# Attention: the mix of probabilities and values is issued ahead of a unit's two scores

## The chip, the core and the metric

The kernel runs on one core of one Trainium2 chip. A core has TensorE (PE in the profile, with its weight loads as PEld), VectorE (DVE), ScalarE (ACT), GpSimd (POOL), and SyncE (SP), which here only issues DMAs. Each engine works through its own instructions in the order written, and semaphores order the engines against each other. The metric is the device time of the whole program in microseconds, the median of repeated runs.

## The reference

Two layers, each an attention-like stage and a feed-forward stage with a residual and a layer norm. The change lies in the softmax attention of the second layer:

```
q = _split(lora_linear(x, Wq, bq, Bq, Aq))
k = _split(lora_linear(x, Wk, bk, Bk, Ak))
v = _split(lora_linear(x, Wv, bv, Bv, Av))
scores = jnp.einsum('bhqd,bhkd->bhqk', q, k) * SCALE
attn = jax.nn.softmax(scores, axis=-1)
out = jnp.einsum('bhqk,bhkd->bhqd', attn, v)
return lora_linear(out, Wo, bo, Bo, Ao)
```

There are 4 batches of 1024 tokens and 16 heads of 32 channels.

## The kernel before, in words

**Steps, halves, units.** Attention runs in 16 steps, numbered n = 4b + g below: batch b (0 to 3), group g of four heads (0 to 3). A step has two halves of 512 queries, and a half 16 units. Unit e (0 to 31 in a step) takes one tile of 128 keys for two of the four heads, so a tile of keys (kt) takes two units, an even one and an odd one. The code for batch 0 and batch 3 is written out, batches 1 and 2 share one loop body.

**What PE issues in a unit, in order** (`body` of the tensor block, from L2189):
- `score`, twice (L2107): keys by queries into `att_score_ps`, which has two banks, one for each of the two scores. A score waits until ACT has read the score before last, the one that used its bank (`exp_made`).
- one or two tiles of `max_scores` (L2090, two matmuls each): the scores of the *next* step, of which DVE takes the row maximum (L1944). Two banks again: tile t waits for the reduction of tile t-2.
- filler, by a plan (`fill_plan`): matmuls of the q and k projections (L2056), of v (L2066) and of the output projection (L2075), 12 for a tile, all through the one bank `att_fill_ps`. The first matmul of a filler tile waits until DVE or ACT has read the tile before it.
- in the units of `MIX_UNITS`, the mix: `weigh` (L2120), probabilities by values for four heads, in 32 columns of the array each. Within a half these are units 4 (two key tiles), 6, 8, 10, 12, 14 (one each). The mix of key tile kt waits for the exponentials of all units up to the odd unit just before the mixing unit.

**The other engines.** ACT makes the exponential of each score (L1846), copies finished q and k tiles (L1818, L1828), and in unit 29 scales the turned row maxima of the next step (L1863) and sends them off by two DMAs (L1856), ahead of and behind that unit's exponentials. POOL adds the probabilities over the key tiles (L1742, L1746), and then what else falls due; `sum_pooled` (L2136) waits for those sums in the unit after a half's end. PE turns the row maxima (`turn_maxes`, L2097) ahead of unit 29's scores, and the first score of the next step waits until their DMAs have landed.

**Where filler lies.** In steps 0, 1, 2, 5, 6, 9, 10, 13 and 14 units 27 to 31 have no filler, and only unit 27 has a tile of maxima. Steps 4, 8 and 12 put a whole output tile (12 matmuls) into unit 28, steps 3, 7 and 11 tiles of v into units 27 to 30. Step 15, the last, has no maxima at all and no filler before unit 23. Elsewhere an odd unit has mostly two tiles of maxima and an even one one, with 0 to 12 filler matmuls. Of the even units that mix (without 4 and 20, and without 28 and 30), 35 have the one maxima tile and no filler, 12 one filler matmul, 10 two.

Of the kernel before, what the change touches and what calls it, by code (L numbers as in the profile page):

```python
# [26 lines left out]
def need(eng, sem, value):  # L27

    if isinstance(value, int) and value <= 0:
        return  # L30
    eng.wait_ge(sem, value)
# [1367 lines left out]
def attention_phase(nc, x_in, x_out, ident, ones, w_hi, w_lo, bias_cols, biases, inverse, exp_scale, out_scale, x_tok, turned,  # L1399
# [20 lines left out]
    HALF_UNITS = KEY_TILES * G_HEADS // PAIR  # L1420
# [10 lines left out]
    M_FIRST, M_END = (3, 4, 5, 4), 28  # L1431
    R_UNIT = 29
    MIX_UNITS = {4: (0, 1), 6: (2,), 8: (3,), 10: (4,), 12: (5,), 14: (6,)}
    TURN_UNITS = {1: (0, 1, 2, 3), 2: (4, 5), 3: (6, 7)}
    PRODUCTS = 3 * KT
    SQUARE = 32

    def is_last(b):
        return isinstance(b, int) and b == BATCH - 1

    def is_first(b):
        return isinstance(b, int) and b == 0

    def max_tiles(g, e):

        units = range(M_FIRST[g], M_END)
        odd = [u for u in units if u % 2]
        twice = MAXES - len(units)
        double = {odd[i * len(odd) // twice] for i in range(twice)}
        counts = [(u in units) + (u in double) for u in range(UNITS)]  # L1450
        return range(sum(counts[:e]), sum(counts[:e + 1]))

    def turns(b, g, e):

        return TURN_UNITS.get(e, ()) if g == 2 and not is_last(b) else ()

    def fill_plan(b, g):
# [28 lines left out]
        for e in range(UNITS):  # L1486
            at = e % HALF_UNITS
            load[e] += 4.4 * len(MIX_UNITS.get(at, ())) + {0: 8.8, 1: 5.0, HALF_UNITS - 1: 5.0}.get(at, 0.0)
            load[e] += 2.0 * len(max_tiles(g, e)) if steps_next else 0.0
# [59 lines left out]
    with ExitStack() as stack:  # L1549
# [76 lines left out]
        def has_next(b, g):  # L1626
            return not (is_last(b) and g == GROUPS - 1)
# [410 lines left out]
        def _(pe):  # L2038
# [60 lines left out]
            def score(n, g, e, i):  # L2099
                half, kt, pair = e // HALF_UNITS, e % HALF_UNITS // 2, e % 2  # L2100
                j = PAIR * pair + i
                if e == 0 and i == 0:

                    pe.wait_ge(rows_stacked, 32 * (n + 1))

                need(pe, exp_made, n * SCORES + PAIR * e + i - 1)
                nc.tensor.matmul(score_ps[:, i], keys[:, g % 2, j, kt * P:(kt + 1) * P],  # L2107
                                 queries[:, g % 2, j, half * CHUNK:(half + 1) * CHUNK],
                                 start=True, stop=True).then_inc(scored, 1)
# [79 lines left out]
            def body(b):  # L2189

                taken = (b, 0, -1, "r", 0) if is_first(b) else (b, 0, b * GROUPS - 1, "v", 5)
                for g in range(GROUPS):
                    n = b * GROUPS + g
                    plan = fill_plan(b, g)
                    for e in range(UNITS):
                        if e == R_UNIT and has_next(b, g):
                            wait_taken(*taken)
                            turn_maxes(n + 1)
                            taken = (b, g, n, "r", 0)
                        tiles = list(max_tiles(g, e)) if has_next(b, g) else []  # L2200
                        score(n, g, e, 0)
                        score(n, g, e, 1)
                        for t in tiles[:1]:
                            max_scores(b, g, n + 1, t)
                        for t in turns(b, g, e):
                            if t >= 4:
                                pe.wait_ge(x_split, (b + 1) * 2 * KT + t - 3)
                            turn(b + 1, t, spare_bank(t))
                        taken = fill(b, g, n, plan[e][0], taken)
                        for t in tiles[1:]:  # L2210
                            max_scores(b, g, n + 1, t)
                        taken = fill(b, g, n, plan[e][1], taken)

                        half, at = e // HALF_UNITS, e % HALF_UNITS
                        for kt in MIX_UNITS.get(at, ()):
                            weigh(b, n, g, half, kt)
                        if at == HALF_UNITS - 1:
                            wait_taken(*taken)
                            sum_tile(n, half, POOLED)
                        if e == HALF_UNITS:  # L2220
                            weigh(b, n, g, 0, KEY_TILES - 1)
                            sum_tile(n, 0, KEY_TILES - 1)
                        if e == HALF_UNITS + 1:
                            sum_pooled(n, 0)
                            taken = (b, g, n, "s", 0)
                        if e == 0 and has_previous(b, g):
                            weigh(b, n - 1, (g - 1) % GROUPS, 1, KEY_TILES - 1)
                            sum_tile(n - 1, 1, KEY_TILES - 1)
                        if e == 1 and has_previous(b, g):
                            sum_pooled(n - 1, 1)  # L2230
                            taken = (b, g, n - 1, "s", 1)
# [115 lines left out]
```

## Time and profile before

| | |
|---|---|
| median of 3 runs | 2856.48 us (2853.91 to 2859.05) |
| the profiled execution | 2856.47 us, its span 2854.7 us |
| PE busy over the span | 2648.9 us (93%) |
| PEld / DVE / ACT / POOL busy | 1254.1 / 1588.3 / 1129.5 / 959.3 us |
| attention, first to last score | 1075.5 to 2332.4 us |

### The profile page before, as it was taken

To read this page: it belongs to the slowest core of one execution; us is meant where nothing else is said; L and a number is where in the kernel's file an instruction comes from. 1 tells how busy PE (TensorE), PEld (TensorE's weight loads), DVE (VectorE), ACT (ScalarE), POOL (GpSimd) and SP (SyncE) were. 2 spreads that over 40 slices of the span, in tenths; PEclk is the share of its full clock that TensorE was granted. 3 is DMA by queue.
4 is the path that set the end of the run, shared out by engine and by line. 5 is a ranking of instruction groups with operands and counts; after the bars stand their busy time and mean duration, and the time that the engine had idled before them with its cause. 6 is when DMAs were issued, how large, how long until landed. Compare 5 with 4: busy or idle time off the path is not lost. (4 is left out here: it accounts for less than half of the span.)

```text
span 2854.7 us, 36493 instructions
## 1 busy us (share of the span) xinstructions
PE 2648.9 (93%) x13043; PEld 1254.1 (44%) x13043; DVE 1588.3 (56%) x2110; ACT 1129.5 (40%) x1838; POOL 959.3 (34%) x544
## 2 busy tenths in 40 slices
PE   7999979999999699999999999998998878999998
PEld 6888855555555422232333223232322224444443
DVE  4788855444467655665566556665555522444343
ACT  2323222222222215665546645566555632222221
POOL 0000000000000116777666767568766760000000
PEclk9999989999999879999999999999999998999999
DMA  5133352100013120212122210213111201001100
GB/s 159 59 137 107 121 195 100 33 30 30 29 60 123 67 89 12 74 46 85 31 67 75 75 46 23 82 45 97 23 60 56 109 1 45 30 30 44 44 30 30
DMA packets 102448, 185.56 MB, mean 65 GB/s; under 512 B 12688, under 2 KB 25104, under 8 KB 101520
## 3 DMA queue, kind: packets, MB, share of 16 engines
q1 hardware_dynamic: 98736, 178.69, 19.1%
q10 hardware_dynamic: 3552, 4.79, 0.5%
q8 instruction: 93, 1.52, 0.2%
q14 instruction: 67, 0.55, 0.1%
HBM read 113.86 MB, written 69.34 MB: 64 GB/s over the span
## 5 line engine op out<-in xcount | busy, mean ns | idle before, releaser
L1846 ACT ACTIVATE att_probs<-att_score_ps,att_exp_scale 128x512 f32<-128x512 f32 x1024 | 644.6, 684 | 478.8 <-PE att_score_ps L2107 466.1
L1944 DVE TENSOR_REDUCE att_row_max<-att_max_ps 128x1 f32<-128x1024 f32 x512 | 608.9, 1219 | 288.3 <-PE att_max_ps L2090 287.2
L1746 POOL TENSOR_TENSOR att_prob_sums<-att_prob_sums,att_probs 128x1024 f32<-128x1024 f32 x256 | 598.9, 2356 | 50.5 <-ACT att_probs L1846 49.0
L2107 PE MATMUL att_score_ps<-att_queries,att_keys 98*128 98x512 f16 x1024 | 328.1, 389 | 54.1 <-ACT att_probs L1846 41.0
L1146 POOL TENSOR_TENSOR ffn_var_eps<-ffn_moments,ffn_eps 128x4 f32<-128x4 f32 x16 | 5.2, 325 | 1015.4 <-DVE ffn_moments L1252 1015.4
L2090 PE MATMUL att_max_ps<-att_keys,att_queries 96*128 96x512 f16 x1024 | 313.0, 395 | 25.1 <-DVE att_row_max L1944 13.7
L2120 PE MATMUL att_mix_ps<-att_probs,att_v 128*32 128x512 f32 x2048 | 270.9, 613 | 2.1 <-DVE att_z L1976 2.0
L2107 PEld LDWEIGHTS att_score_ps<-att_queries,att_keys 98*128 98x128 f16 x1024 | 80.7, 98 | 382.7 <-ACT att_probs L1846 236.7
L1742 POOL TENSOR_TENSOR att_prob_sums<-att_probs 128x1024 f32<-128x1024 f32 x64 | 149.9, 2356 | 294.0 <-ACT att_probs L1846 294.0
L1179 ACT ACTIVATE small<-ffn_gate_ps,gate_scale 128x512 f32<-128x512 f32 x96 | 66.0, 688 | 397.9 <-PE ffn_up_ps L1353 394.9
L1286 DVE TENSOR_TENSOR ffn_products<-ffn_up_ps,ffn_products 128x512 f32<-128x512 f32 x88 | 60.7, 690 | 260.5 <-ACT ffn_products L1179 260.5
L1289 DVE SCALAR_TENSOR_TENSOR small<-ffn_up_ps,up_scale,small 128x512 f32<-128x512 f32 x96 | 71.9, 749 | 220.8 <-ACT small L1179 220.2
L1179 ACT ACTIVATE ffn_products<-ffn_gate_ps 128x512 f32<-128x512 f32 x88 | 52.5, 597 | 348.8 <-PE ffn_up_ps L1353 348.8
L2056 PE MATMUL att_fill_ps<-turned,kept 128*128 128x512 f16 x672 | 176.4, 379 | 10.3 <-DVE att_sums_turned L1955 10.3
L1353 PE MATMUL ffn_gate_ps<-turned,w_gate_up 128*128 128x512 f16 x768 | 182.2, 380 | 1.4 <-DVE turned L1206 1.4
L1353 PE MATMUL ffn_up_ps<-turned,w_gate_up 128*128 128x512 f16 x768 | 181.4, 379 | 0.0
L1353 PE MATMUL ffn_gate_ps<-ffn_splits,kept 128*128 128x512 f16 x704 | 168.0, 382 | 1.4 <-DVE ffn_splits L1206 1.4
L2090 PEld LDWEIGHTS att_max_ps<-att_keys,att_queries 96*128 96x128 f16 x1024 | 94.4, 99 | 170.2 <-DVE att_row_max L1944 58.3
L1353 PE MATMUL ffn_up_ps<-ffn_splits,kept 128*128 128x512 f16 x704 | 166.4, 379 | 0.0
L1365 PE MATMUL ffn_down_ps<-w_down,ffn_hid_hi 128*128 128x512 f32 x384 | 166.3, 433 | 0.0
L1365 PE MATMUL ffn_down_ps<-w_down,ffn_hid_lo 128*128 128x512 f32 x384 | 151.7, 395 | 0.0
L1365 PE MATMUL ffn_down_ps<-turned,ffn_hid_hi 128*128 128x512 f16 x352 | 133.4, 379 | 0.0
(218 smaller groups left out, 3817.5 us busy)
## 6 DMA issues: line engine op xcount, KB each, us to landing
rows<-after_stage SPq DMA_DIRECT2D x24, 1024.0 KB, 8.5
att_query_rows<-small SPq DMA_DIRECT2D x48, 256.0 KB
att_key_rows<-small SPq DMA_DIRECT2D x48, 256.0 KB
att_queries<-att_query_rows SPq DMA_DIRECT2D x32, 384.0 KB, 4.8
att_keys<-att_key_rows SPq DMA_DIRECT2D x32, 384.0 KB, 6.3
ret_x_tok<-in_L_attn_x SPq DMA_DIRECT2D x8, 1024.0 KB, 5.4
after_stage<-kept SPq DMA_DIRECT2D x8, 1024.0 KB, 4.4
after_stage<-ffn_total SPq DMA_DIRECT2D x8, 1024.0 KB, 5.2
```

The lines of the kernel that those rows point to most:

```text
L1179: nc.scalar.activation(gated[:, (u * HT + j) % 2], gate_ps[:, tile_slot(last and u == 1, u, j)], gate_function, scale=scale).then_inc(gate ...
L1289: nc.vector.scalar_tensor_tensor(out=hidden[:, m], in0=up_ps[:, up_slot], scalar=up_scale[:, j:j + 1], in1=gated[:, m], op0=ALU.mult, op1= ...
L1353: last = nc.tensor.matmul(bank[:, tile_slot(final, u, j)], weight[:, k, j * P:(j + 1) * P], part[:, u, k], start=(k == 0 and part is x_hi) ...
L1365: last = nc.tensor.matmul(down_ps[:, t], part[:, j % RING, t * P:(t + 1) * P], w_down[:, j], start=(j == 0 and part is hid_hi), stop=(j == ...
L1742: nc.gpsimd.tensor_tensor(sums, probs[:, 0, heads], probs[:, 1, heads], ALU.add).then_inc(pooled, 1)
L1746: nc.gpsimd.tensor_tensor(sums, sums, probs[:, kt % RING, heads], ALU.add).then_inc(pooled, 1)
L1846: nc.scalar.activation(probs[:, kt % RING, PAIR * pair + i], score_ps[:, i], ACT.Exp, scale=exp_scale[:, 0:1]).then_inc(exp_made, 1)
L1944: nc.vector.tensor_reduce(row_max[:, t:t + 1], max_ps[:, t % 2], AX.XY, ALU.max, negate=True).then_inc(maxed, 1)
L2056: last = nc.tensor.matmul(bank, w_parts[a][:, which, k, group * P:(group + 1) * P], x_parts[c][:, k, half * CHUNK:(half + 1) * CHUNK], sta ...
L2090: last = nc.tensor.matmul(max_ps[:, t % 2, kh], queries[0:3 * HEAD, parity, j, qt * P:(qt + 1) * P], keys[0:3 * HEAD, parity, j, kh * CHUN ...
L2107: nc.tensor.matmul(score_ps[:, i], keys[:, g % 2, j, kt * P:(kt + 1) * P], queries[:, g % 2, j, half * CHUNK:(half + 1) * CHUNK], start=Tr ...
L2120: last = nc.tensor.matmul(mix_ps[j * HEAD:(j + 1) * HEAD, :], v[:, kt, (G_HEADS * g + j) * HEAD:(G_HEADS * g + j + 1) * HEAD], probs[:, kt ...
```

## The change

In a mixing unit other than 4 and 20 (`HEAD_UNIT` within a half), the mix is issued as the first thing of the unit, ahead of its two scores. Before, it was the last. Units 4 and 20 keep theirs at the end. The plan of the filler is not touched, nor is any other engine's program.

```
+    HEAD_UNIT = min(MIX_UNITS)
...
                         tiles = list(max_tiles(g, e)) if has_next(b, g) else []
+                        half, at = e // HALF_UNITS, e % HALF_UNITS
+                        for kt in MIX_UNITS.get(at, ()) if at != HEAD_UNIT else ():
+                            weigh(b, n, g, half, kt)
                         score(n, g, e, 0)
                         score(n, g, e, 1)
...
-                        half, at = e // HALF_UNITS, e % HALF_UNITS
-                        for kt in MIX_UNITS.get(at, ()):
-                            weigh(b, n, g, half, kt)
+                        if at == HEAD_UNIT:
+                            for kt in MIX_UNITS[at]:
+                                weigh(b, n, g, half, kt)
```

PE's instructions at the end of step 14, from unit 25's scores to unit 31's sum (L2129, a matmul of the probabilities with ones). Before:

```order
L2090 MATMUL att_max_ps<-att_keys,att_queries 128x512 x4
L2107 MATMUL att_score_ps<-att_queries,att_keys 128x512 x2
L2090 MATMUL att_max_ps<-att_keys,att_queries 128x512 x2
L2120 MATMUL att_mix_ps<-att_probs,att_v 32x512 x4
L2107 MATMUL att_score_ps<-att_queries,att_keys 128x512 x2
L2090 MATMUL att_max_ps<-att_keys,att_queries 128x512 x2
L2107 MATMUL att_score_ps<-att_queries,att_keys 128x512 x2
L2120 MATMUL att_mix_ps<-att_probs,att_v 32x512 x4
L2097 MATMUL att_fill_ps<-ident,att_row_max 32x128
L2107 MATMUL att_score_ps<-att_queries,att_keys 128x512 x4
L2120 MATMUL att_mix_ps<-att_probs,att_v 32x512 x4
L2107 MATMUL att_score_ps<-att_queries,att_keys 128x512 x2
```

The same place now (lines are one higher):

```order
L2091 MATMUL att_max_ps<-att_keys,att_queries 128x512 x4
L2121 MATMUL att_mix_ps<-att_probs,att_v 32x512 x4
L2108 MATMUL att_score_ps<-att_queries,att_keys 128x512 x2
L2091 MATMUL att_max_ps<-att_keys,att_queries 128x512 x2
L2108 MATMUL att_score_ps<-att_queries,att_keys 128x512 x2
L2091 MATMUL att_max_ps<-att_keys,att_queries 128x512 x2
L2121 MATMUL att_mix_ps<-att_probs,att_v 32x512 x4
L2108 MATMUL att_score_ps<-att_queries,att_keys 128x512 x2
L2098 MATMUL att_fill_ps<-ident,att_row_max 32x128
L2108 MATMUL att_score_ps<-att_queries,att_keys 128x512 x2
L2121 MATMUL att_mix_ps<-att_probs,att_v 32x512 x4
L2108 MATMUL att_score_ps<-att_queries,att_keys 128x512 x4
```

The mixes of units 26, 28 and 30 moved ahead of those units' scores, so that the scores of units 26 and 27, and of 30 and 31, now follow each other without a mix between them.

A place with filler, on PE in step 12, units 5 to 7 (filler of v, L2066). Before:

```order
L2090 MATMUL att_max_ps<-att_keys,att_queries 128x512 x2
L2066 MATMUL att_fill_ps<-kept,turned 128x512 x3
L2107 MATMUL att_score_ps<-att_queries,att_keys 128x512 x2
L2090 MATMUL att_max_ps<-att_keys,att_queries 128x512 x2
L2066 MATMUL att_fill_ps<-kept,turned 128x512 x4
L2120 MATMUL att_mix_ps<-att_probs,att_v 32x512 x4
L2107 MATMUL att_score_ps<-att_queries,att_keys 128x512 x2
```

And now:

```order
L2091 MATMUL att_max_ps<-att_keys,att_queries 128x512 x2
L2067 MATMUL att_fill_ps<-kept,turned 128x512 x3
L2121 MATMUL att_mix_ps<-att_probs,att_v 32x512 x4
L2108 MATMUL att_score_ps<-att_queries,att_keys 128x512 x2
L2091 MATMUL att_max_ps<-att_keys,att_queries 128x512 x2
L2067 MATMUL att_fill_ps<-kept,turned 128x512 x4
L2108 MATMUL att_score_ps<-att_queries,att_keys 128x512 x2
```

Here the mix moved between the end of one tile of v (the three matmuls) and the start of the next (the four).

## Rows read from the trace of the kernel before

**Rows 1.** Page, part 5, costliest groups: busy, mean ns | idle before, releaser.

```profile
L1846 ACT ACTIVATE att_probs<-att_score_ps,att_exp_scale 128x512 f32<-128x512 f32 x1024 | 644.6, 684 | 478.8 <-PE att_score_ps L2107 466.1
L2120 PE MATMUL att_mix_ps<-att_probs,att_v 128*32 128x512 f32 x2048 | 270.9, 613 | 2.1 <-DVE att_z L1976 2.0
```

**Rows 2.** What PE waited for, whole span: us in total, times, longest us.

```profile
PE att_score_ps L2107 <- ACT att_probs L1846: 41.0, 99, 1.5
PE att_max_ps L2090 <- DVE att_row_max L1944: 13.7, 38, 1.9
PE att_fill_ps L2075 <- DVE rows L1928: 10.7, 12, 1.2
PE att_score_ps L2107 <- DMA att_queries<-att_max_rows: 7.4, 6, 3.0
```

**Rows 3.** Timeline, step 15 units 5 to 8: start, length, engine, [idle before].

```profile
2275.60 0.61 PE L2107 MATMUL att_score_ps<-att_queries,att_keys 98*128 98x512 f16 x2
2276.03 2.44 ACT L1846 ACTIVATE att_probs<-att_score_ps,att_exp_scale 128x512 f32<-128x512 f32 x4 [0.98 <-PE att_score_ps L2107]
2276.77 0.39 PE L2107 MATMUL att_score_ps<-att_queries,att_keys 98*128 98x512 f16 x1 [0.56 <-ACT att_probs L1846]
2277.35 0.39 PE L2107 MATMUL att_score_ps<-att_queries,att_keys 98*128 98x512 f16 x1 [0.19 <-ACT att_probs L1846]
2277.67 1.06 PE L2120 MATMUL att_mix_ps<-att_probs,att_v 128*32 128x512 f32 x8
2278.67 0.60 PE L2107 MATMUL att_score_ps<-att_queries,att_keys 98*128 98x512 f16 x2
...
2279.84 0.39 PE L2107 MATMUL att_score_ps<-att_queries,att_keys 98*128 98x512 f16 x1 [0.56 <-ACT att_probs L1846]
```

**Rows 4.** Timeline, end of step 14, unit 27 to step 15's first score.

```profile
2258.10 0.60 PE L2107 MATMUL att_score_ps<-att_queries,att_keys 98*128 98x512 f16 x2
...
2259.27 0.39 PE L2107 MATMUL att_score_ps<-att_queries,att_keys 98*128 98x512 f16 x1
...
2261.16 0.29 PE L2097 MATMUL att_fill_ps<-ident,att_row_max 128*32 128x128 f32 x1
...
2261.49 0.27 ACT L1863 ACTIVATE att_max_rows<-att_fill_ps 32x128 f16<-32x128 f32 x1 [0.53 <-PE att_fill_ps L2097]
2261.78 0.53 ACTq L1856 DMA_DIRECT2D att_queries<-att_max_rows  x1
...
2262.41 0.69 ACT L1846 ACTIVATE att_probs<-att_score_ps,att_exp_scale 128x512 f32<-128x512 f32 x1 [0.66 <-PE att_score_ps L2107]
...
2263.15 0.39 PE L2107 MATMUL att_score_ps<-att_queries,att_keys 98*128 98x512 f16 x1 [1.27 <-ACT att_probs L1846]
...
2265.05 0.60 PE L2107 MATMUL att_score_ps<-att_queries,att_keys 98*128 98x512 f16 x2
...
2266.58 0.60 PE L2107 MATMUL att_score_ps<-att_queries,att_keys 98*128 98x512 f16 x2
```

**Rows 5.** Timeline, step 14, scores of units 23 and 25 with unit 24's maxima tile.

```profile
2250.32 0.60 PE L2107 MATMUL att_score_ps<-att_queries,att_keys 98*128 98x512 f16 x2
...
2252.68 0.60 PE L2090 MATMUL att_max_ps<-att_keys,att_queries 96*128 96x512 f16 x2 [0.22 <-DVE att_row_max L1944]
...
2254.21 0.60 PE L2107 MATMUL att_score_ps<-att_queries,att_keys 98*128 98x512 f16 x2
```

**Rows 6.** Timeline of unit 6, step 9, then step 12: start, length, [idle before].

```profile
1805.42 0.60 PE L2090 MATMUL att_max_ps<-att_keys,att_queries 96*128 96x512 f16 x2
1807.21 0.39 PE L2075 MATMUL att_fill_ps<-kept,att_z_hi 128*128 128x512 f16 x1 [1.19 <-DVE rows L1928]
...
2045.50 0.59 PE L2090 MATMUL att_max_ps<-att_keys,att_queries 96*128 96x512 f16 x2
2046.54 1.04 PE L2066 MATMUL att_fill_ps<-kept,turned 128*128 128x512 f16 x4 [0.45 <-DVE att_v L1920]
```

**Rows 7.** Timeline, step 15: PE's wait for POOL's sums, POOL behind it.

```profile
2296.67 1.06 PE L2136 MATMUL att_fill_ps<-att_prob_sums,ones 128*32 128x512 f32 x8 [1.21 <-POOL att_prob_sums L1746]
...
2301.45 4.70 POOL L1742 TENSOR_TENSOR att_prob_sums<-att_probs 128x1024 f32<-128x1024 f32 x2
...
2312.00 0.58 PE L2075 MATMUL att_fill_ps<-kept,att_z_hi 128*128 128x512 f16 x1 [5.57 <-POOL att_z_lo L1758]
```

**Rows 8.** Stretches: length, busy by engine (x instructions), then PEclk, the granted clock.

```profile
1045.00:1070.00 25.00, 21.94 (x43) 2.85 (x44) 25.00 (x22) 0.00 (x0) 0.00 (x0) 0.50 0.29 79
2276.80:2291.00 14.20, 11.00 (x59) 2.24 (x60) 0.00 (x0) 11.41 (x19) 14.20 (x8) 1.00 0.01 1
...
1612.00:1619.00 7.00, 6.74 (x38) 1.14 (x37) 0.00 (x0) 4.09 (x7) 3.16 (x2) 0.76 0.28 99
```

## The prediction, made before the changed kernel ran

> **What bounds the kernel now.** I read the page's costliest groups first, then what PE waited for, then the timeline of attention unit by unit. ACT, DVE and POOL have slack in all: ACT is idle 478.8 us before its exponentials, nearly all of it waiting for scores [rows 1], and PE waits 41.0 us for exponentials, 13.7 for maxima, 10.7 for the output filler's reader and 7.4 for the row-maxima DMA [rows 2]. So attention is bound by PE's own work where there is filler, and by a loop between PE and ACT where there is none. The reader should see the loop's constants in the step without filler [rows 3]. A first score at 2275.60 has its exponential start at 2276.03 (0.43 on). The next unit's first score comes at 2276.77 (1.17 on) and its second at 2277.35 (1.75 on, 0.58 behind the first where 0.22 would do). Four exponentials in a row end at 2278.47, 2.87 behind the first score. A pair of units takes 2279.84 - 2276.77 = 3.07. The mix takes 2278.67 - 2277.67 = 1.00 until the next score, and in this order it costs nearly nothing: it runs while ACT makes the exponentials of the same unit's scores, which it doesn't need. Idle time before the mixes is only 2.1 us in the whole span [rows 1].
>
> **What the change does to the loop.** It adds and removes no instruction. The mix of unit e needs the exponentials of unit e-1's second score, and now nothing of unit e is ahead of it. Queued behind it on PE are unit e's two scores, and for those ACT waits, then POOL and the next mix. So the mix leaves the shadow of the exponentials and comes into the chain: scores, exponentials of both units, mix, scores. Three consequences, all from [rows 3]:
> - A mix can't start before 0.43 + 1.26 (two exponentials, half of a run of four, rounded up) + 0.09 = 1.78 behind the preceding unit's first score.
> - Without the mix between them, a mixing unit and the next are at least 1.17 apart, and the second score of the next is held to 1.75.
> - A pair takes at least 1.00 + 2.87 + 0.08 = 3.95, however little filler it has. With enough filler it takes what it took.
>
> The Trainium skill (TensorE: Matmul & The Clock Gate, Part 2, Step-by-step) says that PE's queue pulls only weight loads ahead and that matmuls stay in program order. What the trace shows agrees: no score starts ahead of a waiting instruction of an earlier unit, as the matmul at 2296.67 that waited 1.21 for POOL with the next scores behind it [rows 7]. Could scores pass a waiting mix, all the terms below would be nothing.
>
> **The terms.**
>
> A. *Ends of the nine steps without filler.* Before, from unit 27's first score (2258.10) to unit 28's 1.17, from there to unit 30's 2263.15 - 2259.27 = 3.88, to unit 31's 1.90, to the next step's 1.53 [rows 4]. Now the mix of unit 28 starts at 1.78 and the scores at 2.78: +1.61. From there unit 28's exponentials end at 1.69, the scaling of the row maxima (0.27) and the DMA's issue (0.53, and 0.10 to the next exponential) follow, unit 29's two exponentials (1.26), unit 30's mix (0.06 + 1.00): 4.97 instead of 3.88, +1.09. Unit 31's scores come 1.17 behind unit 30's instead of 1.90, -0.73, but the second is held 0.36 longer. Sum +2.34, nine times 21.1. The next step's first score also waits for the DMA, whose issue moves by about 1.2 only. Of the fifteen boundaries six show this wait, 7.4 us in all [rows 2], and one that falls to a slow clock; the later scores use up about 5 us of it. **+16** (10.8 if every end were bound by the DMA, 21 if none).
>
> B. *Ends of steps 3, 4, 7, 8, 11, 12.* Steps 4, 8 and 12 have a whole output tile in unit 28, whose reader the turn of the maxima now meets without a mix between (+0.45), and unit 30 as in A without its lead (+1.25): 1.7 each. In steps 3, 7, 11 the turn waits for v's reader (+0.9) and unit 30 gets 0.1 back: 0.8 each. **+7.5**.
>
> C. *Step 15.* Units 6 to 14, five pairs, go from 3.07 to 3.95, and the lead mix adds its share: +4.8. But PE waits 1.2 for POOL's sums at the half's end already, so 3.5 is left; and POOL, busy with the bias until 2301.45, starts the second half's sums late anyway (unit 18's exponentials were done at about 2299.35), so what reaches the output filler at 2312.00 is 3.5 - 2.1 = 1.4 [rows 7]. Units 24 to 30 have little filler, 1.7 more. **+3**.
>
> D. *Short even units in mid-step.* With one filler matmul such a unit lasts 0.43 + 0.43 + 0.22 = 1.08 to the next score, 0.09 under 1.17, and the second score is held 0.36: 12 times 0.45 = 5.4. With two, only the hold of 0.24: 10 times, 2.4. With none, 35 of them: a pair takes 2254.21 - 2250.32 = 3.89 already, by a held second score and a wait for DVE at 2252.68 [rows 5], both of which the earlier mix covers, against 3.95. Nearly even. But in 15 of them a q tile has ended in the unit before, and ACT's copy of it, one more instruction of an exponential's size (684 ns [rows 1]), now lies in the chain: 0.5 each, 7.5, and 20 times 0.06. **+16**.
>
> E. *Readers no longer covered.* The mix used to stand between a filler tile that ended in a mixing unit and the next tile's start. For v and output tiles that is so in 14 units. DVE must first reduce a maxima tile, then read the bank. The nearest rows are the mirrored places, where two reductions stand ahead: waits of 2046.54 - 2045.50 - 0.43 = 0.61 and 1807.21 - 1805.42 - 0.43 = 1.36 [rows 6]. With one reduction, 0 to 1.0; I take 0.7, by the smaller. **+10** (0 to 14).
>
> F. *Readers now covered.* Those mirrored waits go, as the mix now fills them up to its own 1.07: in steps 5, 9, 13 units 6, 8, 10 (1.07, 0.9, 0.2), in 4, 8, 12 units 6, 8, 26 (0.6, 0.15, 1.07), 4.0 by three, and 1 for small ones. **-13**. What is late next there is the same matmul at the same time, since DVE's reading doesn't move; only the mix behind it is gone.
>
> G. *Clock.* The granted clock was 0.50 in a stretch in which PE had 43 matmuls in 25 us, 1.00 in step 15's pairs with 59 in 14.2, and 0.76 over a light step end [rows 8]. The new pairs have a quarter fewer matmuls in the same time, the step ends too. A fall costs at most what the clock lost there, 0.24 of 7 us = 1.7; 1.2 is my estimate, since part of it is waiting. I take three more, **+3**; none to all nine ends and step 15: 0 to 17.
>
> Sum: 16 + 7.5 + 3 + 16 + 10 - 13 + 3 = 42.5. The profiled execution took 2856.47 with a span of 2854.7, and the median is 2856.48, so the sum is added to that: **2899**.
>
> **Rivals.**
> - *Faster.* One mechanism: ACT has idle time, so by the time PE reaches a mix the exponentials are done, if my 1.78 is met by work almost everywhere; then only the covered waits count. F's 13, and the held scores and maxima waits that stood in even units behind two maxima tiles, some 14 times 0.6 = 8.4 (the 3.89 of [rows 5] less ten matmuls of 0.215 and a mix of 1.07 is 0.67): 2856.5 - 21 = 2835. It decides at an odd unit's content of 1.3 us behind its first score's 0.43. Against it: two maxima tiles are 0.86 and nothing else stands in the units 27, 29 and those of step 15.
> - *No difference.* D and E near nothing and A at its DMA bound: 10.8 + 7.5 + 3 - 13 = 8 at least, so within 5.7 only if the ends too are hidden: 2857. For it speaks that six boundaries wait for the DMA anyway.
> - *The clock falls in all light stretches.* G at 17, and step 15's mixes slower: 2856.5 + 39.5 + 17 = 2913 and up, to 2920.
> - *Slower, but by the ends alone*: A at 10.8, B, C, D without the copy's 7.5, E at nothing, F: 10.8 + 7.5 + 3 + 8.5 - 13 = 17, so 2873.
> - That the change doesn't do what it says: PE's order shows the mix ahead of the scores at both places printed above, so it gets no chance.
>
> **How the numbers follow.** Forecast as summed, 2882 to 2912: 0.72. Clock, above 2912: 0.10. Ends alone, 2863 to 2882: 0.11. Within 0.2% (5.7 us, about what a measurement of this kernel can tell from none): 0.04. Faster: 0.03. The range that leaves out no more than two in ten is 2876 to 2918.
>
> **What would show it.** In the new profile, PE's mixes have a wait for exponentials of tens of us where they had none; the pairs of step 15 are 3.95 apart by their first scores; unit 27 of step 14 to step 15's first score is 10.8 instead of 8.5; PE's wait for the DMA is nearly gone; the output filler's wait in unit 6 of steps 5, 9, 13 falls from 1.36 to about 0.3, and new waits for DVE appear in odd units of steps 3, 7, 11. It would be wrong if step 15's pairs stayed near 3.07, or if the waits for DVE in odd units were far from 0.7.

## The result: 2934 us, 2.75% slower, and above the range

The changed kernel takes 2934.23 us (median of 4 runs, 2932.77 to 2936.35) against 2855.88 us for the kernel before on the same chip: a ratio of 1.0275 (1.0262 to 1.0287), or 78 us. The forecast was 2899, with a range up to 2918. The direction held and the size did not: 35 us are missing from the sum. The profiled execution took 2932.77 us, with a span of 2930.9 us.

The costliest groups in the page of the changed kernel (part 5: busy, mean ns | idle before, and what ended most of it):

```profile
L1847 ACT ACTIVATE att_probs<-att_score_ps,att_exp_scale 128x512 f32<-128x512 f32 x1024 | 643.5, 684 | 560.4 <-PE att_score_ps L2108 550.3
...
L2108 PE MATMUL att_score_ps<-att_queries,att_keys 98*128 98x512 f16 x1024 | 352.7, 406 | 56.1 <-ACT att_probs L1847 44.6
...
L2121 PE MATMUL att_mix_ps<-att_probs,att_v 128*32 128x512 f32 x2048 | 285.4, 643 | 40.2 <-ACT att_probs L1847 37.9
```

PE's waits in the changed kernel, by what was waited for (us in total, times, longest us):

```profile
PE att_score_ps L2108 <- ACT att_probs L1847: 44.6, 154, 0.7
PE att_mix_ps L2121 <- ACT att_probs L1847: 37.9, 41, 2.0
...
PE att_max_ps L2091 <- DVE att_row_max L1945: 9.6, 20, 1.9
...
PE att_score_ps L2108 <- DMA att_queries<-att_max_rows: 3.0, 1, 3.0
```

These answer to [rows 1] and [rows 2]. The mixes had 2.1 us of idle time before them and now have 40.2, of which 37.9 is waiting for exponentials: the mix has come into the loop, as forecast. The wait for the row-maxima DMA has fallen from 7.4 us in six places to one of 3.0. ACT's idle time grew by 81.6 us (560.4 - 478.8), about what the kernel lost, and nearly all of it (550.3 of 560.4) still ends with a score. One more number of the costliest groups is to be read beside the others: the mean length of a mix matmul went from 613 to 643 ns, with the same instruction count and shape. That this is the clock is shown below.

The same is seen in place. The end of step 14 in the timeline of the changed kernel (start, length, engine, [idle before]):

```profile
2319.86 0.39 PE L2108 MATMUL att_score_ps<-att_queries,att_keys 98*128 98x512 f16 x1
...
2321.61 1.06 PE L2121 MATMUL att_mix_ps<-att_probs,att_v 128*32 128x512 f32 x8 [0.34 <-ACT att_probs L1847]
2322.61 0.61 PE L2108 MATMUL att_score_ps<-att_queries,att_keys 98*128 98x512 f16 x2
...
2326.41 1.07 PE L2121 MATMUL att_mix_ps<-att_probs,att_v 128*32 128x512 f32 x8 [1.67 <-ACT att_probs L1847]
2327.41 0.61 PE L2108 MATMUL att_score_ps<-att_queries,att_keys 98*128 98x512 f16 x2
2328.58 1.19 PE L2108 MATMUL att_score_ps<-att_queries,att_keys 98*128 98x512 f16 x2 [0.56 <-ACT att_probs L1847]
2329.70 1.94 PE L2130 MATMUL att_fill_ps<-att_probs,ones 128*32 128x512 f32 x8
2331.57 1.04 PE L2108 MATMUL att_score_ps<-att_queries,att_keys 98*128 98x512 f16 x2
```

Against [rows 4]: unit 27 to unit 28 takes 2322.61 - 2319.86 = 2.75 (forecast 2.78), unit 28 to unit 30 takes 4.80 (forecast 4.97). Up to there the step end is what was forecast. Then the lengths double: a group of eight matmuls for the sums takes 1.94 where it took 1.06, and the next scores 1.04 where they took 0.60. From unit 27 to the next step's first score it is 2331.57 - 2319.86 = 11.71, not the forecast 10.8. In step 1 the clock falls one unit earlier and the whole end, from unit 27 to unit 1 of the next step, goes from 10.87 to 17.42 us.

Step 15, a pair of units and the start of the next by their first scores (same columns):

```profile
2349.02 1.03 PE L2108 MATMUL att_score_ps<-att_queries,att_keys 98*128 98x512 f16 x2
2350.41 1.19 PE L2108 MATMUL att_score_ps<-att_queries,att_keys 98*128 98x512 f16 x2 [0.35 <-ACT att_probs L1847]
2352.37 1.94 PE L2121 MATMUL att_mix_ps<-att_probs,att_v 128*32 128x512 f32 x8 [0.78 <-ACT att_probs L1847]
2354.24 1.03 PE L2108 MATMUL att_score_ps<-att_queries,att_keys 98*128 98x512 f16 x2
```

The pair takes 2354.24 - 2349.02 = 5.22, where [rows 3] had 3.07 and the forecast 3.95. Its mix takes 2354.24 - 2352.37 = 1.87 to the next score instead of 1.00. Here is the granted clock of three such stretches of the changed kernel (length, busy by engine with its instructions, then PEclk, DMA share, GB/s), and under it that of the end of step 1 in the kernel before:

```profile
2342.00:2366.00 24.00, 17.65 (x64) 2.48 (x60) 0.00 (x0) 11.96 (x20) 24.00 (x13) 0.64 0.00 0
2319.80:2335.60 15.80, 12.33 (x55) 2.28 (x55) 2.70 (x3) 8.22 (x15) 7.92 (x4) 0.78 0.01 2
1218.00:1233.00 15.00, 12.33 (x51) 1.93 (x51) 0.60 (x2) 6.46 (x11) 5.66 (x3) 0.66 0.18 55
```

```profile
1209.00:1220.00 11.00, 9.22 (x59) 2.29 (x57) 1.61 (x3) 7.79 (x14) 8.48 (x5) 1.00 0.11 27
```

PEclk goes from 1.00 to between 0.64 and 0.78: PE spends between 44% and 72% of such a stretch at the lower of its two levels (1.2 instead of 2.4 GHz). Over the whole execution the mean granted clock is 0.971 before and 0.955 after. Since there are two levels, the time at the lower is 2 x (1 - clock) x span: 2 x 0.029 x 2854.7 = 165.6 us before and 2 x 0.045 x 2930.9 = 263.8 us after. That is 98 us more, where the forecast gave three falls for 3 us. By place, added up over the fifteen step ends (unit 27 to unit 1 of the next step), PE was at the lower level for 15.4 us before, in four of them, and for 94.0 us after, in thirteen; in step 15 for 6.8 and 27.3 us. The rest of the program changed little.

### The profile page after: what moved, and what is told of

Same layout as the page of the kernel before. It is cut to its first block and busy times, and to the rows that moved or that the text cites. A ratio compares the mean times of both kernels' runs of the same rounds, so it can differ in the third digit from the quotient of the medians.

```text
span 2930.9 us, 36493 instructions
## 1 busy us (share of the span) xinstructions
PE 2701.8 (92%) x13043; PEld 1253.6 (43%) x13043; DVE 1591.9 (54%) x2110; ACT 1128.5 (39%) x1838; POOL 958.2 (33%) x544
## 5 line engine op out<-in xcount | busy, mean ns | idle before, releaser
L1847 ACT ACTIVATE att_probs<-att_score_ps,att_exp_scale 128x512 f32<-128x512 f32 x1024 | 643.5, 684 | 560.4 <-PE att_score_ps L2108 550.3
L2108 PE MATMUL att_score_ps<-att_queries,att_keys 98*128 98x512 f16 x1024 | 352.7, 406 | 56.1 <-ACT att_probs L1847 44.6
L2121 PE MATMUL att_mix_ps<-att_probs,att_v 128*32 128x512 f32 x2048 | 285.4, 643 | 40.2 <-ACT att_probs L1847 37.9
```

The source lines that it names most:

```text
L1847: nc.scalar.activation(probs[:, kt % RING, PAIR * pair + i], score_ps[:, i], ACT.Exp, scale=exp_scale[:, 0:1]).then_inc(exp_made, 1)
L2121: last = nc.tensor.matmul(mix_ps[j * HEAD:(j + 1) * HEAD, :], v[:, kt, (G_HEADS * g + j) * HEAD:(G_HEADS * g + j + 1) * HEAD], probs[:, kt ...
```

## The experiments

Two theories stood at the start. By the first, the missing 35 us are the clock: the waits are as forecast, and at half speed the scores, the mix and the sums, which are now one behind another in the chain, take longer. By the second, the waits themselves are larger than forecast, and the clock only shows the idle time. To place the mix, every kernel here asks a small function, `mix_place(b, g, e)`: "first" is ahead of the scores (the changed kernel), "last" at the end of the unit (the kernel before), "behind" right behind the two scores. The diffs are shortened: they show what it returns, against the changed kernel written with the same function. Each ratio is against runs of the kernel before on the same chip: 2854.31 us beside "ends kept", "only the ends", "padded" and "behind the scores", 2856.93 beside "before, padded", "readers kept" and the two selective ones, 2854.82 beside "only the ends, padded" and the two of step 15.

**Ends kept.** Units 28 and 30 have their mix at the end again; all else is as changed.

```diff
-                return "last" if at == HEAD_UNIT else "first"
+                return "last" if at == HEAD_UNIT or e in (28, 30) else "first"
```

> The changed kernel, but units 28 and 30 of every step keep their mix at the end. Theory 1 (the light step ends carry most of the loss, part as waits behind the exponentials, part because the clock falls there): their 56 us, read from both traces between unit 27 and the next step's unit 1, go, so 2934 - 56 = 2878, and half-clock time in attention falls from 109 us towards the 37 of before. Rival (the clock falls follow the whole order, not the ends): only the waits of the ends go, 24 us, 2910, and half-clock time stays above 80.

Measured: 2878.98 us, ratio 1.0081 (1.0065 to 1.0098), 24.7 us over the kernel before; clock 0.967. So the ends hold some 54 of the 78 us, against a forecast of 23.5 for their waits.

**Only the ends.** The complement.

```diff
-                return "last" if at == HEAD_UNIT else "first"
+                return "first" if e in (28, 30) else "last"
```

> The kernel before, but units 28 and 30 have their mix ahead of the scores. Theory 1: 2856 + 56 = 2912. Rival: 2856 + 24 = 2880. Together with the run that keeps the ends it also tells whether the two parts add up to the whole 78.

Measured: 2903.16 us, ratio 1.0168 (1.0151 to 1.0185), +48.9 us; clock 0.958. The two halves nearly add up (24.7 + 48.9 = 73.6 of 78). The end of step 1 in this kernel's timeline:

```profile
1212.64 0.60 PE L2108 MATMUL att_score_ps<-att_queries,att_keys 98*128 98x512 f16 x2
...
1215.39 0.60 PE L2108 MATMUL att_score_ps<-att_queries,att_keys 98*128 98x512 f16 x2
...
1219.20 1.93 PE L2121 MATMUL att_mix_ps<-att_probs,att_v 128*32 128x512 f32 x8 [1.67 <-ACT att_probs L1847]
1221.06 1.03 PE L2108 MATMUL att_score_ps<-att_queries,att_keys 98*128 98x512 f16 x2
...
1225.44 0.89 PE L2108 MATMUL att_score_ps<-att_queries,att_keys 98*128 98x512 f16 x2
```

Unit 27 to 28 is 2.75 here, at full speed. Unit 28 to 30 is 5.67, since the mix at 1219.20 lasts 1.86 to the next score, and unit 30 to the next step's first score is 4.38.

**Changed kernel with padding.** In the waits of the changed kernel PE gets matmuls whose result nobody reads: two behind the turn of the maxima in every step that has one, eight at the end of unit 29 and three at the end of unit 30 where that unit has no filler (all steps but 3, 7, 11 and 15), and four or three in units 5 to 14 of step 15. The work of the kernel is whole; nothing else moves. If the clock is the cause, this takes it away and leaves the waits.

```diff
+            def pad(g, count):
+                for _ in range(count):
+                    nc.tensor.matmul(max_ps[:, 0, 0], queries[0:3 * HEAD, g % 2, 0, 0:P],
+                                     keys[0:3 * HEAD, g % 2, 0, 0:CHUNK], start=True, stop=True)
...
                             turn_maxes(n + 1)
+                            pad(g, 2)
...
                         taken = fill(b, g, n, plan[e][1], taken)
+                        if has_next(b, g) and not plan[e][0] and not plan[e][1]:
+                            pad(g, {29: 8, 30: 3}.get(e, 0))
+                        if not has_next(b, g) and 5 <= e < 15:
+                            pad(g, 4 if e % 2 else 3)
```

> The changed kernel with matmuls added whose result nobody reads, put where PE waits in light stretches: in steps without filler 2 behind the turn of the maxima, 8 at the end of unit 29, 3 at the end of unit 30, and in step 15 units 5 to 14 four at the end of an odd and three at the end of an even unit. They are 0.215 us each at full clock and fit into the waits (1.75, 0.73, 0.86 us). Theory 1 (about 35 to 40 us of the 78 is the clock): the clock stays at 1.0 in these stretches, half-clock time in attention falls below 60 us and the time to about 2900. Rival (a slow clock costs little where PE waits anyway): 2930 to 2940.

Measured: 2898.16 us, ratio 1.0150 (1.0133 to 1.0167), clock 0.974. More matmuls make the kernel 36.1 us faster than the changed one, and it lands near the forecast: 43.9 us over its own kernel before, where the waits alone were forecast at 39.5. The padded stretches in its windows, first the end of step 14 and then step 15:

```profile
2291.70:2307.50 15.80, 14.22 (x81) 3.67 (x81) 3.69 (x5) 10.17 (x19) 7.98 (x4) 1.00 0.01 2
2315.80:2331.50 15.70, 14.94 (x80) 4.25 (x76) 0.00 (x0) 9.74 (x16) 15.70 (x8) 1.00 0.01 1
```

And the same two places in its timeline:

```profile
2291.78 0.39 PE L2108 MATMUL att_score_ps<-att_queries,att_keys 98*128 98x512 f16 x1
...
2294.53 0.60 PE L2108 MATMUL att_score_ps<-att_queries,att_keys 98*128 98x512 f16 x2
...
2299.34 0.61 PE L2108 MATMUL att_score_ps<-att_queries,att_keys 98*128 98x512 f16 x2
...
2302.40 0.60 PE L2108 MATMUL att_score_ps<-att_queries,att_keys 98*128 98x512 f16 x2
...
2318.75 1.06 PE L2121 MATMUL att_mix_ps<-att_probs,att_v 128*32 128x512 f32 x8
2319.75 0.61 PE L2108 MATMUL att_score_ps<-att_queries,att_keys 98*128 98x512 f16 x2
...
2322.68 1.07 PE L2121 MATMUL att_mix_ps<-att_probs,att_v 128*32 128x512 f32 x8
2323.68 0.60 PE L2108 MATMUL att_score_ps<-att_queries,att_keys 98*128 98x512 f16 x2
```

Unit 27 to 28 is 2.75 (forecast 2.78), 28 to 30 is 4.81 (4.97), unit 27 to the next step's first score 2302.40 - 2291.78 = 10.62 (10.8), a pair of step 15 is 2323.68 - 2319.75 = 3.93 (3.95), and the mix takes 1.00. The distances of the first scores, added up by place and compared with the kernel before, say where the 36 us lie. The step ends are 56.4 us longer in the changed kernel and 23.5 in the padded one, which has 3.4 us of them at the lower level instead of 94.0. Step 15 is 9.3 us longer and 4.3. The insides of the other steps are 12.4 us longer and 12.3. In steps 3 and 11, whose ends are at full clock in both kernels, both are 1.4 us longer. So the padding gives back time where the clock had fallen and nowhere else, and that decides for the first theory. That 23.5 is also the forecast sum of A and B owes something to luck, as is worked out below.

**Only the ends, padded.** The same for the ends by themselves.

```diff
-                return "last" if at == HEAD_UNIT else "first"
+                return "first" if e in (28, 30) else "last"
...
+                            pad(g, 2)
...
+                            pad(g, {29: 8, 30: 3}.get(e, 0))
```

> Units 28 and 30 alone have the mix ahead of the scores (2903 without more), and in steps without filler matmuls whose result nobody reads are added in PE's waits there: 2 behind the turn of the maxima, 8 at the end of unit 29, 3 at the end of unit 30. Theory (of the 48 us that the ends cost, the waits make 23.5, terms A and B of the prediction, and the fallen clock the rest): 2855 + 23.5 = 2879. Rival (the clock is a sign of the waits and costs nothing of its own): 2903.

Measured: 2874.86 us, ratio 1.0059 (1.0045 to 1.0072), +20.0 us; clock 0.971. Of the ends' 48.9 us over the kernel before, some 20 stay with full clock and 29 go with the padding. The same place as above, and its clock:

```profile
1209.17 0.60 PE L2108 MATMUL att_score_ps<-att_queries,att_keys 98*128 98x512 f16 x2
...
1211.92 0.60 PE L2108 MATMUL att_score_ps<-att_queries,att_keys 98*128 98x512 f16 x2
...
1215.73 1.07 PE L2121 MATMUL att_mix_ps<-att_probs,att_v 128*32 128x512 f32 x8
1216.73 0.60 PE L2108 MATMUL att_score_ps<-att_queries,att_keys 98*128 98x512 f16 x2
...
1219.79 0.60 PE L2108 MATMUL att_score_ps<-att_queries,att_keys 98*128 98x512 f16 x2
```

```profile
1211.00:1223.00 12.00, 11.60 (x70) 3.44 (x71) 0.75 (x2) 6.77 (x12) 7.22 (x4) 1.00 0.14 38
```

Unit 27 to 28 is 2.75 in both; 28 to 30 falls from 5.67 to 4.81, and unit 30 to the next step from 4.38 to 3.06.

**Before, padded.** If padding helps by itself, the kernel before must gain too. Six unread matmuls at the end of unit 29; this diff is against the kernel before.

```diff
                         taken = fill(b, g, n, plan[e][1], taken)
+                        if has_next(b, g) and not plan[e][0] and not plan[e][1]:
+                            pad(g, {29: 6}.get(e, 0))
```

> The kernel before with the same six added matmuls at the end of unit 29, nothing moved. Clock theory: 2855 - 10 = 2845. Rival (a fall costs nothing where PE waits): 2855 or above.

Measured: 2855.26 us, ratio 0.9997 (0.9987 to 1.0007). I had expected a gain of some 10 us and there is none that can be told, so the padding is no large gain of its own. But it had little to take away: the mean clock of its eleven executions is 0.9725 and that of the kernel before 0.9703, 13 us less at the lower level. It would be wrong to read from this that a fall costs nothing in the old order. Here is the end of step 8, unit 27 to unit 1 of step 9, first in the kernel before and then in "step 15 alone" (below), which has the same instructions there:

```profile
1778.10:1794.40 16.30, 14.17 (x76) 3.78 (x72) 5.59 (x12) 8.26 (x14) 4.68 (x4) 0.90 0.13 35
```

```profile
1773.90:1788.80 14.90, 12.78 (x77) 3.79 (x73) 5.58 (x12) 8.26 (x14) 4.69 (x4) 1.00 0.14 38
```

The same work takes 1.4 us longer with the clock at 0.90. Over all step ends this padded kernel is 4.3 us shorter than the profiled execution of the kernel before, whose ends had 15.4 us at the lower level where it has none.

**Step 15 alone**, without and with padding. The first half of step 15 only, then the same with three unread matmuls at the ends of units 5 to 14.

```diff
-                return "last" if at == HEAD_UNIT else "first"
+                return "first" if is_last(b) and g == 3 and at != HEAD_UNIT and e < HALF_UNITS else "last"
...
+                        if not has_next(b, g) and 5 <= e < 15:
+                            pad(g, 3)
```

> The mix ahead of the scores only in the first half of step 15. Waits alone (five pairs from 3.07 to 3.95, 1.2 of it taken up by POOL, 2.1 more by POOL's later start): +1.4, 2856. With the clock fallen in the pairs, 5.22 each as in the changed kernel's trace: +9.9 at the half's end, 2.1 of it taken up behind it, 2863.

> As the run before, with three matmuls whose result nobody reads at the end of each of units 5 to 14 of step 15, 0.65 us in waits of 0.7 to 0.9. If the clock is what the pairs lose beyond the waits, the pairs come back to 3.95 and the time to 2856 to 2858. If it isn't, the pairs stay at 5.2 and the time at 2863 or above.

Measured: 2860.04 us, ratio 1.0013 (1.0002 to 1.0023), +5.2 us, clock 0.969; padded 2856.99, ratio 1.0004 (0.9994 to 1.0014), +2.2 us, clock 0.972. The part of term C that lies in the first half was 1.4. By the whole time the two differ by 3 us, about as much as what can be told, but the traces are clear. First the same stretch of both, without padding and with it, then a pair of the padded one:

```profile
2274.00:2290.00 16.00, 12.04 (x42) 1.67 (x38) 0.00 (x0) 8.05 (x13) 16.00 (x8) 0.62 0.00 0
```

```profile
2274.00:2290.00 16.00, 14.46 (x77) 3.92 (x77) 0.32 (x1) 10.58 (x18) 16.00 (x8) 1.00 0.00 1
```

```profile
2279.54 0.61 PE L2108 MATMUL att_score_ps<-att_queries,att_keys 98*128 98x512 f16 x2
...
2283.45 0.60 PE L2108 MATMUL att_score_ps<-att_queries,att_keys 98*128 98x512 f16 x2
```

With padding the pairs take 3.91, and from unit 1 to unit 16 it is 4.6 us longer than in the kernel before (forecast 4.8). Without it three of the five pairs take 5.22, and to unit 16 it is 10.0 us longer, as was expected.

**Readers kept.** As the first experiment, and the mix is last too in the 14 units in which it covers DVE's reading of a v or output tile (term E).

```diff
+                if at == HEAD_UNIT or e in (28, 30):
+                    return "last"
+                if is_first(b):
+                    covered = {0: (6, 8), 3: (24, 26)}
+                else:
+                    covered = {0: (22,), 1: (12,), 3: (24, 26)}
+                if is_last(b) and g == 3:
+                    covered = {}
+                return "last" if e in covered.get(g, ()) else "first"
```

> As the kernel that keeps the ends (2879), and besides the mix stays last in the 14 units in which a tile of v or of the output ends (term E of the prediction: units 6 and 8 of step 0, 24 and 26 of steps 3, 7, 11, 22 of 4, 8, 12, 12 of 5, 9, 13). Prediction's term: 14 times 0.7 = 10 us less, 2869. Rival (the reader is done in time, term E near 0): 2879.

Measured: 2873.8 us, ratio 1.0070 (1.0052 to 1.0088), +16.9 us against the +24.7 of "ends kept". The two ran on different chips; by the medians E is 2878.98 - 2873.8 = 5.2 us, by the differences to their own kernels before 7.8. Either is less than the 10 forecast, and the two intervals overlap, so the size of E rests on the trace. The changed kernel's timeline shows why, at units 27 and 29 of step 11:

```profile
2077.15 0.60 PE L2091 MATMUL att_max_ps<-att_keys,att_queries 96*128 96x512 f16 x2
2078.00 2.12 PE L2067 MATMUL att_fill_ps<-kept,turned 128*128 128x512 f16 x9 [0.25 <-DVE att_v L1921]
...
2083.16 0.28 PE L2098 MATMUL att_fill_ps<-ident,att_row_max 128*32 128x128 f32 x1 [0.86 <-DVE att_v L1921]
```

Where one reduction of maxima stands ahead of the reader the filler waits 0.25 + 0.17 = 0.42 in all, not 0.7 (the start is 0.85 behind the maxima tile, where 0.43 would do). The turn in unit 29, a place of B, waits 0.86 against the forecast 0.9.

This kernel also shows the pairs of step 15 without any padding and at full clock:

```profile
2298.56 0.61 PE L2108 MATMUL att_score_ps<-att_queries,att_keys 98*128 98x512 f16 x2
...
2302.48 0.60 PE L2108 MATMUL att_score_ps<-att_queries,att_keys 98*128 98x512 f16 x2
```

A pair takes 3.92 here and 5.22 in the changed kernel, with the same instructions: 6.8 us of step 15's first half are at the lower level here and 23.9 there. So it is not the unread matmuls that make a pair shorter, and the order alone doesn't settle in which execution the clock falls.

**Behind the scores.** The mix comes right behind the two scores wherever the changed kernel has it first. It should cover the same readers as the change without entering the loop.

```diff
-                return "last" if at == HEAD_UNIT else "first"
+                return "last" if at == HEAD_UNIT else "behind"
```

> In all mixing units but 4 and 20 the mix comes right behind the two scores, ahead of maxima and filler. Theory: what costs is only that the mix stands between the exponentials and the next scores; behind the scores it waits for nothing and runs beside ACT, but still covers the waits of the filler and of the maxima: 2856 - 13 - 8 + 10 (v and output tiles whose reader it no longer covers) = 2845. Rival (what costs is that the mix no longer fills the gap at the unit's end, ahead of the next unit's scores): the scores' waits behind short units stay, 2870 or more.

Measured: 2869.6 us, ratio 1.0050 (1.0033 to 1.0067): +15.3 us where a gain was expected. One line of its waits, the same columns as above:

```profile
PE att_max_ps L2091 <- DVE att_row_max L1945: 18.7, 40, 1.9
```

The loop is out of it (PE's wait for exponentials before mixes is gone), but the maxima tiles now wait longer for DVE's reductions: 18.7 us, against 13.7 in [rows 2] and 9.6 in the changed kernel. By the distances of the units the ends are 10.9 us longer, 1.4 to 1.9 each in steps 3, 4, 7, 11 and 12. There the turn of the maxima still waits for a reader that the mix no longer covers; that is term B without A. The expectation counted the covered readers and those of E, and forgot B. The rest of the miss is not accounted for place by place.

**Selective.** So the mix is put behind the scores only where the kernel before has filler or maxima waiting: in the places of term F, in unit 24 of steps 5, 9 and 13, and in units 6, 8 and 10 of steps 3, 7 and 11. It stays last elsewhere.

```diff
+                if g == 3 and e in (6, 8, 10) and not is_last(b):
+                    return "behind"
+                covers = {0: (6, 8, 26), 1: (6, 8, 10, 24)}.get(g, ())
+                return "behind" if e in covers and not is_first(b) else "last"
```

> The mix stays last, but comes right behind the two scores where the trace of before showed filler or maxima waiting: units 6, 8, 26 of steps 4, 8, 12, units 6, 8, 10, 24 of steps 5, 9, 13, units 6, 8, 10 of steps 3, 7, 11. Theory (the mix covers those waits, term F of the prediction, and costs nothing behind the scores): 1.8 + 2.6 + 0.5 us by three, 2855 - 15 = 2840. Rival (what is covered there is late again at the next tile, since DVE's reading sets the pace): 2850 to 2855.

Measured: 2846.4 us, ratio 0.9962 (0.9950 to 0.9974), 10.5 us faster than the kernel before. That prices F and the added places at about 10.5 (7.4 to 14.3) in this order, forecast 13 for F. By the distances of the units, steps 4, 5, 8, 9, 12 and 13 are 14.1 us shorter between them.

**Selective, padded.** With the six unread matmuls of "before, padded" too.

```diff
+                        if has_next(b, g) and not plan[e][0] and not plan[e][1]:
+                            pad(g, {29: 6}.get(e, 0))
```

> As selective, and six matmuls whose result nobody reads at the end of unit 29 in the steps without filler there, 1.3 us where PE waits 1.4 to 1.6 for an exponential. Clock theory: the falls at the step ends, 34 us of half clock in attention before, get rarer, 10 us less than selective: 2830. Rival: the same as selective, or later by the added work.

Measured: 2842.0 us, ratio 0.9949 (0.9933 to 0.9966), clock 0.972 against 0.967. This is the fastest version here and beats both kernels, by 15 and 92 us. I had expected 2830. Its lead over "selective", on the same chip, is 4.4 us by the medians and 4.7 +- 2.8 by the means. The step ends of both have the old order, so this too says that a fall of the clock costs something there.

## Why the prediction had most of the waits right and the sum wrong

| term | forecast | measured | from |
|---|---|---|---|
| A + B, step ends | +23.5 | +23.5; +20.0 | distances of units, padded; only the ends, padded |
| C, step 15 | +3 | +4.3 | distances of units, padded |
| of it its first half | +1.4 | +2.2; +5.2 | step 15 alone, padded; not padded |
| D + E + F, inside the steps | +13 | +12.4 | distances of units, changed kernel |
| of it E | +10 | +5 to +8 | ends kept less readers kept |
| of it F | -13 | -10.5 | selective, with more places than F's |
| G, clock | +3 | +36 | changed kernel less padded: 2934.2 - 2898.2 |

- **The loop** was right in its constants where the clock was at its full level: 2.75 for 2.78 and 4.81 for 4.97 in five of the nine light ends, 3.93 for 3.95 in step 15. (The terms given for 4.97 add up to 4.91.) In the light ends of steps 1, 5, 9 and 13 of the padded kernel, unit 27 to 28 takes 3.25 in place of 2.78, which A had not foreseen. No score passed a waiting mix.
- **A + B** hit its number with some luck. The comparison is with a kernel before whose own ends had 15.4 us at the lower level. Against "before, padded", whose ends have none, the padded kernel's ends are 27.8 us longer: 15.9 in A's nine (forecast 16) and 11.9 in B's six (forecast 7.5). B was too small: in steps 3 and 11 an end costs 1.4 where 0.8 was forecast, and in step 7, where the clock fell in the padded kernel too, 3.9.
- **Readers now covered** were right. In unit 6 of step 9 the timeline of the changed kernel shows what is left of the 1.36 of [rows 6]:

```profile
1853.77 0.60 PE L2091 MATMUL att_max_ps<-att_keys,att_queries 96*128 96x512 f16 x2
1854.64 0.39 PE L2076 MATMUL att_fill_ps<-kept,att_z_hi 128*128 128x512 f16 x1 [0.27 <-DVE rows L1929]
```

  Here 1854.64 - 1853.77 - 0.43 = 0.44 is left; the forecast was about 0.3.
- **D** was not measured by itself. "Ends kept" is 17.6 us longer inside its steps; with E at 5.2 and F at -10.5 the rest is 17.6 - 5.2 + 10.5 = 23, not 16. In the changed kernel the total is 5 less, and the difference lies in step 14. In the kernel before, PE waits 4.0 us there at unit 5 for the DMA of the keys, and 4.7 in "ends kept"; in the changed kernel that wait is gone, and step 14 is 5.7 us shorter inside than before. "Only the ends", which has the old order inside the steps, shows the same: a wait of 1.3 there, and 5.2 us less. So it is the longer ends that leave the DMA more time. The 12.4 for a forecast of 13 thus owes something to two errors that cancel: D was too small, and this gain was not in the sum.
- **G is the step that failed.** The prediction took three falls at 1.2 us each and capped the term at 17 us, at one fall of "at most what the clock lost there, 0.24 of 7 us" for each of ten places. The price of such a fall was about right: 0.24 of 7 us is 3.4 us at the lower level, which at the 0.33 a us read below is 1.1. What it had wrong is how much time PE spends at the lower level. Three such falls are 10 us and ten are 34; it grew by 98, in nearly all step ends and in step 15's pairs, and there it lasts longer than in [rows 8]: 0.22 of 15.80 us lost at the end of step 14 is 7 us at the lower level, 0.34 of 15.00 at the end of step 1 is 10, 0.36 of 24.00 in step 15 is 17. So the term measured 36 us, not 3. The end of step 1 takes 17.42 us in the changed kernel and 14.69 in the padded one, against 10.87 before: 3.8 us of it are waits and 2.7 the clock. In the changed kernel and in "step 15 alone" the clock, once down in step 15's pairs, stays down to their end. That the slower chain holds itself there is my reading; no run here tells it apart.
- **The rival "the clock falls in all light stretches"** named the mechanism and got 0.10; its 2913 to 2920 fell short by the same cap.

The exchange rate can be read from all executions of a kernel, each with its time at the lower level by the formula above. Between changed and padded, 36.6 us of span go with 116 us at the lower level (270 against 154), 0.31 a us. Between only the ends, without and with padding, it is 27.5 us for 85, 0.32. Of the kernel before there are 39 executions on one chip, with clocks from 0.968 to 0.973 and times from 2850 to 2862 us: the line through them has 0.33 us for each us at the lower level (0.26 to 0.40). So in the old order too a fall has its price, though the line takes in the whole program and can't say where. The comparison of the kernel before without and with padding, 13 us at the lower level for which this rate would give 4 us, measured 1.7 with an interval from a gain of 3.7 to a loss of 2.0, too coarse to tell.

The Trainium skill (TensorE: Matmul & The Clock Gate, section "HAM oscillation — how this bites in real kernels") attributes to a kernel whose groups of matmuls are parted by waits for DMA that it starts each group at the lower level, and works out the loss as half of the time spent there. The trace agrees on the swinging between the levels, but not on the half: here it is about a third of that time, as part of it is spent waiting for ACT, whose exponentials keep their 684 ns (page of the changed kernel, as in [rows 1]).

## What to carry to other kernels

Before an instruction is moved from the shadow of another engine's work into the chain, look at how light PE is in the new waits, and price every such stretch once with the matmuls of the chain at half speed, not only with the new wait: in this case the clock cost more (36 us) than the step ends' waits (23.5). Ask how long the clock will stay down, and not only how often it falls: the price of one fall was right here, and the time at the lower level was not. If the change can't be avoided, unread matmuls in the waits give that part back and show at once how much of the loss is clock. A move that pays in some places and costs in others is made in the paying places alone: here ten unit positions in three kinds of step gave 10.5 us, where the same instruction moved in all mixing units but 4 and 20 cost 15 us behind the scores and 78 ahead of them.

## What the runs showed of the hardware

- The same eight-matmul mix takes 1.00 us to the next score at the upper clock level and 1.87 at the lower, 87% more. From a unit's first score to the next unit's, where ACT sets most of the time, it is 1.17 (2276.77 - 2275.60 in [rows 3]) and 1.39 (2350.41 - 2349.02 in the changed kernel), 19% more.
- The clock's price doesn't need the new order: the end of step 8, with the same instructions, takes 16.30 us at a granted clock of 0.90 and 14.90 at 1.00.
- The same instructions don't always bring the same clock: step 15's pairs are 5.22 apart in the changed kernel and 3.92 in "readers kept". From one execution of the kernel before to the next the mean clock goes from 0.968 to 0.973, and the longer ones are those with the lower clock, 0.33 us for each us at the lower level.
- None of PE's waits for exponentials ahead of a mix is longer than 2.0 us, and PE is drawn busy for 12.33 of 15.80 us in the end of step 14; still the granted clock of that stretch is 0.78. With 81 matmuls in 15.80 us in place of 55, in the padded kernel's end of step 14, it was 1.00. A light chain can lower the clock without one long stop, and PE's share of busy time over the span (92% after, 93% before) doesn't tell of it.
